# Identity products in TensorE's long waits, the context's high parts all on ScalarE, and a convolution norm that reads PSUM

## The edit

ScalarE makes all eight high parts of the next batch's context. Those of the second half are made at t = 4 right after the even head's probabilities, and GpSimd makes the four low parts of that half at t = 4 before the odd head's low probabilities. A new helper, `keep_running`, issues products of the identity with itself, whose results nobody reads, at seven places of TensorE's order. The convolution's norm reads its statistics from PSUM, in four banks; its transposes back are woven between the next blocks and the first three query products; the query products use two banks instead of four, in both layers. Because the norm after the convolution counts on `ln_y` no more, later waits on it are shifted by eight.

```diff
             def half_lo(n, c, i):
-                if c >= 2 and i == 1:
-                    wait_apart(pool, A.half_own, 2 * n + c - 1)
-                else:
-                    wait_apart(pool, A.half_hi, 6 * n + 4 * i + c + 1)
+                wait_apart(pool, A.half_hi, 8 * n + 4 * i + c + 1)
                 src, hi, lo = half_part(c, i)
                 nc.gpsimd.tensor_tensor(lo, src, hi, ALU.subtract).then_inc(A.half_lo, 1)
-            def half_own(n, c):
-                wait_apart(pool, A.late_b, 16 * (n + 1))
-                src, hi, _ = half_part(c, 1)
-                nc.gpsimd.tensor_copy(hi, src).then_inc(A.half_own, 1)
...
                     for t in range(PAIRS):                      # GpSimd
                         if t == 4 and not last:
-                            half_own(b + (NB - 1) * L, 2)
-                            half_own(b + (NB - 1) * L, 3)
+                            for c in range(C):
+                                half_lo(b + (NB - 1) * L, c, 1)
                         odd_probs_lo(L, b, t)
...
-                        if t == 4 and not last:
-                            for c in range(C):
-                                half_lo(b + (NB - 1) * L, c, 1)
...
                     for t in range(PAIRS):                      # ScalarE
                         even_probs(b, t)
+                        if t == 4 and not last:
+                            for c in range(C):
+                                half_hi(L, b + 1, c, 1)
...
-                        if t in (2, 4) and not last:
-                            half_hi(L, b + 1, 0, t // 2 - 1)
-                            half_hi(L, b + 1, 1, t // 2 - 1)
+                        if t == 2 and not last:
+                            half_hi(L, b + 1, 0, 0)
+                            half_hi(L, b + 1, 1, 0)
...
+            def keep_running(bank, n):                          # TensorE
+                for _ in range(n):
+                    nc.tensor.matmul(bank[:, 0:P], ident[:, :], ident[:, :], start=True, stop=True)
...
+                    if last:                                    # attention, before the output projection
+                        pe.wait_ge(A.k_lo, 8 * (b + 1 + NB * L))
+                        keep_running(psJ, 28)
                     pe.wait_ge(A.o_lo, b + 1 + (NB if L else 0))
...
                 for b in range(NB):
+                    if b == 4:
+                        keep_running(psJ, 24)
                     transpose_x(base + b, b)
...
-                    mm = three(bank4[u % 4][:, 0:HALF], ...)    # query products
+                    mm = three(q_bank[u % 2][:, 0:HALF], ...)
...
+            pe.wait_ge(conv_done, C * (NB + 1))                 # norm after the convolution
+            for b in range(4):
+                conv_transposed(b)
+            values(0, 0, 4)
+            transpose_x(LN_CONV, 0)
+            conv_transposed(4)
...
+                query(0, wqo, u)
+                if u < 3:
+                    transpose_x(LN_CONV + 5 + u, 5 + u)
...
+                if not cur:                                     # retention, its last round
+                    keep_running(psO, 20)
...
+            keep_running(bank4b[1], 8)                          # ahead of the retention
             retention_values(0)
+            keep_running(bank4b[1], 14)
             retention_scores(0)
...
+            keep_running(psO, 18)                               # ahead of layer 1's first keys
             for i in range(2):
                 keys(1, 0, 0, i, weights="wk1")
...
+            def conv_norm(b):                                   # VectorE
+                dve.wait_ge(ln_in, LN_CONV + b + 1)
+                norm_stats(LN_CONV + b, b % 2, conv_bank[b % 4][0:T, :])
+            def conv_apply(b):
+                norm_apply(LN_CONV + b, b % 2, conv_bank[b % 4][0:T, :], b)
```

More of the change, by code:

```diff
@@ L233, in decoder_kernel @@
         bank4 = [t[:, i:i + KA] for i in (0, KA) for t in psS]
+        conv_bank = [psO[:, :], psJ[:, :], psT[:, 0:KA], psT[:, KA:2 * KA]]
         def tx_at(n):
-            return (bank4[2 + n % 2] if n // NB == LN_FFN0 // NB else bank4[n % 4])[:, 0:C * T]
+            if n // NB == LN_CONV // NB:
+                return bank4[n % 2 * 2][:, 0:C * T]
+            if n // NB == LN_FFN0 // NB:
+                return bank4[2 + n % 2][:, 0:C * T]
+            return bank4[n % 4][:, 0:C * T]
+        q_bank = [bank4[1], bank4[3]]
         nraw = psS[0][0:T, KEYS + 2 * T:KEYS + 2 * T + 2]
@@ L260, in sems @@
             return namedtuple("Sems", names)(*[sem(prefix + n) for n in names.split()])
-        A = sems("att_", "ctx_in0 ctx_in1 more_in late_a late_b ctx_hi ctx_even ctx_odd half_hi half_own half_lo k_mm k_hi k_lo kd_out0 kd_out1 ks_in0 ks_in1 ks_in2 ks_in3 v_mm v_hi v_lo "
+        A = sems("att_", "ctx_in0 ctx_in1 more_in late_a late_b ctx_hi ctx_even ctx_odd half_hi half_lo k_mm k_hi k_lo kd_out0 kd_out1 ks_in0 ks_in1 ks_in2 ks_in3 v_mm v_hi v_lo "
                          "q_mm q_hi q_lo q_out0 q_out1 qs_in0 qs_in1 qs_in2 qs_in3 s_mm maxed nm_hi nm t_mm rows_set st_mm exped pt_hi lo_even lo_odd pv_mm "
@@ L590, in shift, with add_bias @@
                   .then_inc(A.shift, 1)
[L592 to L596, removed]
+            def add_bias(L, b, n, done):
+                if not (isinstance(n, int) and n == NB):
+                    wait_apart(pool, ln_y, n - NB)
+                nc.gpsimd.tensor_tensor(resid[:, 0, :], x_res[:, b, :], rows[:, :], ALU.add).then_inc(done, 1)
             def split_ffn0(n):
@@ L614, in batch @@
                                 half_lo(b + (NB - 1) * L, c, 0)
-                        if t == 4 and not last:
-                            for c in range(C):
-                                half_lo(b + (NB - 1) * L, c, 1)
                         if t == 6:
-                            add_bias(L, b, None, base + b, A.resid_done)
+                            add_bias(L, b, base + b, A.resid_done)
                         if L == 0 and last and t - 1 in FFN0_AT:
@@ L778, in half_hi @@
                 else:
-                    act.wait_ge(A.late_a, 16 * (n + 1))
+                    act.wait_ge((A.late_a, A.late_b)[i], 16 * (n + 1))
                 if c == 0:
@@ L783, in half_hi, with query_hi @@
                 nc.scalar.activation(hi, src, ACT.Copy).then_inc(A.half_hi, 1)
[L785 to L796, removed]
+            def query_hi(L, u):
+                n = 2 * C * L + u
+                act.wait_ge(A.q_mm, n + 1)
+                if u >= 2:
+                    act.wait_ge((A.q_out0, A.q_out1)[u % 2], 16 * (n // 2))
+                dst, src = qst[:, u % 2, 0, :], q_bank[u % 2][:, 0:HALF]
+                if L == 0:
+                    nc.scalar.activation(dst, src, ACT.Identity, bias=col("bq", u % C)).then_inc(A.q_hi, 1)
+                else:
+                    nc.scalar.activation(dst, src, ACT.Copy).then_inc(A.q_hi, 1)
             def keys_hi(L, b, g, i):
@@ L937, in _ @@
                 values_hi(0, 0, j)
[L938 to L944, removed]
+            values_hi(0, 0, 4)
+            transposed_hi(LN_CONV, 0)
+            transposed_hi(LN_CONV + 1, 1)
+            values_hi(0, 0, 5)
+            for b in range(2, 5):
                 transposed_hi(LN_CONV + b, b)
             act.wait_ge(A.mask_out, 16)
-            queries_hi(0)
+            for u in range(2 * C):
+                query_hi(0, u)
+                if u < 3:
+                    transposed_hi(LN_CONV + 5 + u, 5 + u)
             for i in range(2):
@@ L1076, in _ @@
                 values_hi(1, 0, j)
-            queries_hi(1)
+            for u in range(2 * C):
+                query_hi(1, u)
             for i in range(2):
@@ L1185, in keys_lo, with query_lo @@
                     nc.vector.tensor_tensor(lo, psJ[:, 0:kn], hi, ALU.subtract).then_inc(A.k_lo, 1)
[L1187 to L1195, removed]
+            def query_lo(L, u):
+                dve.wait_ge(A.q_hi, 2 * C * L + u + 1)
+                hi, lo, src = qst[:, u % 2, 0, :], qst[:, u % 2, 1, :], q_bank[u % 2][:, 0:HALF]
+                if L == 0:
+                    nc.vector.scalar_tensor_tensor(lo, src, col("bq", u % C), hi, ALU.add, ALU.subtract)\
+                      .then_inc(A.q_lo, 1)
+                else:
+                    nc.vector.tensor_tensor(lo, src, hi, ALU.subtract).then_inc(A.q_lo, 1)
             def values_lo(L, b, j):
@@ L1262, in add_residual @@
                     nc.vector.tensor_tensor(y[:, 0, :], psO[0:T, 0:D], resid[:, 0, :], ALU.add).then_inc(ln_y, 1)
-                    dve.wait_ge(ln_y, base + b + 1)
+                    dve.wait_ge(ln_y, base - NB + b + 1)
                 def batch(b, last, first=False):
@@ L1390, in _ @@
             values_lo(0, 0, 3)
[L1391 to L1401, removed]
+            def conv_norm(b):
[3 more added lines that the diff above has]
+                norm_apply(LN_CONV + b, b % 2, conv_bank[b % 4][0:T, :], b)
```

(75 more changed lines are left out.)

## The computation

```python
x = _layernorm(x + _L0_attn_ref(x, ...))        # convolution with a decaying complex filter, times x
x = _layernorm(x + _L0_xattn_ref(x, ctx, ...))  # 16 heads, keys and values from ctx
x = _layernorm(x + _L0_ffn_ref(x, ...))         # low-rank, gelu
x = _layernorm(x + _L1_attn_ref(x, ...))        # retention with rotary, group norm
x = _layernorm(x + _L1_xattn_ref(x, ctx, mask, ...))
x = _layernorm(x + _L1_ffn_ref(x, ...))         # ternary, gated, four wide products

def _L0_xattn_ref(query, bank, Wq, bq, Wk, bk, Wv, bv, Wo, bo):
    q = split_heads(query @ Wq + bq)
    k = split_heads(bank @ Wk + bk)
    v = split_heads(bank @ Wv + bv)
    attn = softmax(einsum('bhqd,bhkd->bhqk', q, k) / scale)
    out = einsum('bhqk,bhkd->bhqd', attn, v)
    return out.transpose(0, 2, 1, 3).reshape(B, -1, D) @ Wo + bo
```

## Baseline

| | |
|---|---|
| median of 3 runs | 2371.09 us (2369.63 to 2378.52) |
| profiled execution | 2373.31 us, its span 2371.5 us |
| PE busy | 2140.3 us, 90% |
| DVE, ACT, POOL busy | 1048.1 us (44%), 960.9 us (41%), 803.0 us (34%) |
| chain that ended last | PE 55%, DVE 4%, POOL 3%, ACT 3% |
| granted TensorE clock, mean | 0.937 |

### Profiler output for the unedited kernel

The page is one execution under the profiler, slowest core; times in us unless marked ns, Lnnn a source line. Parts: engine busy times, 40 slices in busy tenths (PEclk is TensorE's granted clock), DMA queues, the critical chain, the costliest instruction groups (busy, mean ns, idle before and its releaser), DMA issues.

```text
span 2371.5 us, 36464 instructions
## 1 busy us (share of the span) xinstructions
PE 2140.3 (90%) x12528; PEld 1972.1 (83%) x12528; DVE 1048.1 (44%) x1707; ACT 960.9 (41%) x1667; POOL 803.0 (34%) x665
## 2 busy tenths in 40 slices
PE   5799999999878797789999999979999999999997
PEld 4788878888767676778788888869999999999987
DVE  7455656556555486346555556646500003000032
ACT  3355545455552354255554555532222223111141
POOL 0334333234445433343323333222222222222234
PEclk9899999999779787999999999979999999999999
DMA  4455445445311100464544554311111111111123
GB/s 162 126 151 143 129 130 152 116 131 141 116 57 32 47 0 18 138 174 123 152 132 116 143 150 122 106 47 60 62 63 59 56 61 62 62 61 54 62 73 98
DMA packets 131162, 230.57 MB, mean 97 GB/s; under 512 B 40024, under 2 KB 84312, under 8 KB 130968
## 3 DMA queue, kind: packets, MB, share of 16 engines
q1 hardware_dynamic: 131096, 229.71, 33.4%
HBM read 174.12 MB, written 55.53 MB: 97 GB/s over the span
## 4 chain that ended last, share of the span: by engine, by line
PE 55%; DVE 4%; POOL 3%; ACT 3%; issue 2%; DMA 1%; SPq 0%; POOLq 0%; DVEq 0%; ACTq 0%
PE psS L319 11%; PE psS L321 11%; PE psS L320 11%; PE psO L1736 3%; PE psJ L319 2%; PE psJ L320 2%; PE psJ L321 2%; PE psT L319 2%; PE psT L320 2%; PE psT L321 2%; PE psS L1695 1%; PE psT L1722 1%; POOL cT_lo L544 1%; PE psO L319 1%; PE psS L1722 1%
## 5 line engine op out<-in xcount | busy, mean ns | idle before, releaser
L741 POOL TENSOR_TENSOR fw_lo<-raw,fw_hi 128x1024 fp32r<-128x1024 f32 x96 | 236.5, 2464 | 550.3 <-ACT fw_hi L1019 550.3
L319 PE MATMUL psS<-hid_hi,fw_hi 128*128 128x400 f32 x1152 | 397.8, 345 | 3.5 <-DVE hid_lo L1622 3.0
L321 PE MATMUL psS<-hid_hi,fw_lo 128*128 128x400 f32 x1152 | 398.9, 346 | 0.0
L320 PE MATMUL psS<-hid_lo,fw_hi 128*128 128x400 f32 x1152 | 398.5, 346 | 0.0
L556 POOL TENSOR_TENSOR pT<-p,pT 128x600 fp32r<-128x600 f32 x128 | 188.7, 1474 | 608.5 <-ACT pT L837 607.2
L1213 DVE TENSOR_REDUCE psS<-psS 100x1 f32<-100x722 f32 x256 | 234.7, 917 | 228.3 <-PE psS L1695 227.9
L319 PE MATMUL psJ<-cT_hi,wk_hi 128*128 128x362 f32 (+1 forms) x512 | 191.5, 374 | 92.3 <-POOL cT_lo L544 53.5
L1622 DVE TENSOR_TENSOR hid_lo<-h_act,hid_hi 128x800 fp32r<-128x800 f32 x32 | 38.9, 1281 | 530.1 <-ACT hid_hi L1108 530.1
L319 PEld LDWEIGHTS psS<-hid_hi,fw_hi 128*128 128x128 f32 x1152 | 217.1, 188 | 7.1 <-DVE hid_lo L1622 4.7
L321 PEld LDWEIGHTS psS<-hid_hi,fw_lo 128*128 128x128 f32 x1152 | 218.4, 190 | 0.0
L320 PEld LDWEIGHTS psS<-hid_lo,fw_hi 128*128 128x128 f32 x1152 | 217.0, 188 | 0.0
(11 more groups left out here) (306 smaller groups left out, 4530.5 us busy)
## 6 DMA issues: line engine op xcount, KB each, us to landing
kS<-k_parts SPq DMA_DIRECT2D x384, 180.5 KB
raw<-ffn_dram SPq DMA_DIRECT2D x96, 512.0 KB, 3.4
k_parts<-kst SPq DMA_DIRECT2D x64, 362.0 KB, 3.3
k_parts<-kst SPq DMA_DIRECT2D x64, 360.0 KB, 2.9
ctx_raw<-ctxT_dram SPq DMA_DIRECT2D x32, 361.0 KB, 3.8
qS<-q_parts SPq DMA_DIRECT2D x192, 50.0 KB, 2.5
q_parts<-qst SPq DMA_DIRECT2D x16, 400.0 KB, 2.7
ctx_late<-ctxT_dram SPq DMA_DIRECT2D x14, 362.0 KB, 4.4
```

The lines of the kernel that those rows point to most:

```text
L319: nc.tensor.matmul(out, st[0], mv_[0], start=first, stop=False)
L320: nc.tensor.matmul(out, st[0], mv_[1], start=False, stop=False)
L321: return nc.tensor.matmul(out, st[1], mv_[0], start=False, stop=last)
L741: nc.gpsimd.tensor_tensor(fw.lo[:, e, :], raw[:, e, :], fw.hi[:, e, :], ALU.subtract)\
```

## Timing with the edit

Run time went down by 4.4%.

The changed kernel takes 2270.32 us (2265.95 to 2272.02, four runs) against 2374.13 us for the kernel before in the same comparison: a ratio of 0.956, 95% interval 0.9534 to 0.9586, or 103.8 us less. The forecast was 2277 us, within 2252 to 2315 us.

What follows compares the result with a forecast made beforehand. The prediction took TensorE to bound both attention stages. It summed 80 us at the hand-overs, 8 us from identity products and 8 us from the convolution's norm to about 96 us saved, forecasting 2277 us, range 2252 to 2315 us.

Steps and rivals of the forecast that it cites:

- The long wait would vanish and no new one on ScalarE would come: TensorE's key products wait for the next batch's low parts, about 3.6 us at 14 hand-overs; forecast gone, low parts 4 us earlier.
- GpSimd causes it: At each hand-over GpSimd makes two high parts (0.93 us), passes the odd head's probabilities, and only then subtracts.
- The wait has a second price, the clock: After the idle stretch TensorE's clock stands at 0.50 from about 279 to 285 us, losing about 2.7 us per hand-over.
- The sum of both: Wait plus slow clock at 14 hand-overs in both attention layers: 14 x (3.6 + 2.7) = 88 us, 80 taken.
- The 8 us taken off: Taken from the 88 us, for small waits (maxima, query rows) that would come up as TensorE catches up.
- Identity products ahead of the projection and the transposes, some 8 us: Fillers in long waits before the last output projection and transposes keep the following clock up: 2 us at about four places.
- The convolution's norm, some 8 us: The norm loses a copy and its waits on two banks, and its transposes overlap the query products: some 8 us gained.
- Two query banks instead of four: Query products on two banks instead of four should cost little; no size given.

## Afterwards

### Why the prediction was right

**The main cause.** GpSimd's order of work held up the low parts of the next batch's context, and TensorE waited for them once per batch. With only those four subtractions put back behind the odd head's probabilities, the changed kernel took 2357.2 us instead of 2270.3 us: 86.9 of the 103.8 us hang on it. TensorE's waits for these parts were 53.5 us before, 54.8 us with the old order, and 3.2 us in the changed kernel. The new order works because ScalarE now has its first two high parts ready early; that this part is needed too is read from the trace of the kernel before and was not tried by a run.

**The long wait would vanish and no new one on ScalarE would come.** Right. ScalarE's four copies took 1.7 us of a stretch in which it had been idle 2.34 us, and its next key copy still waited 0.74 us for TensorE. The low parts were forecast about 4 us earlier; counted from ScalarE's key copy in pair 4 the last of them came 7.5 us later before (280.85 - 273.35) and 2.3 us later after (257.64 - 255.37), so 5.2 us earlier.

**GpSimd causes it by making two high parts itself, passing the odd head's probabilities, and only then subtracting.** Half right. The prediction named both and did not part them. With the two copies back on GpSimd but ahead of the probabilities the kernel took 2272.1 us, so the copies cost nothing that can be measured; the order did. With all high parts made early by ScalarE and only the subtractions in their old place, GpSimd stood idle 3.86 us, for 3.2 us of it with all four high parts at hand. And the prediction left out ScalarE's half of the cause: in the kernel before ScalarE, too, made its two high parts behind the odd head's probabilities, at 275.48 to 276.38 us, and GpSimd's subtractions began at 277.18 us, so GpSimd's own order alone could have gained little more than 1 us there.

**The wait has a second price, the clock.** Right in kind, too large in size. Behind the 3.7 us of idleness the granted clock had been 0.50, the 1.2 GHz level, for some 5 to 6 us of full work. With 15 identity products in that wait of the kernel before, the data came no sooner, the clock stayed at 1.00 and 29.2 us were gained, 2.1 us per hand-over against 2.7 forecast. The forecast took its 2.7 us from a single hand-over, at 279 us, and that was one of the slow ones: what took 6.2 us there took 4.9 us at others and 5.6 us on the mean of the 14, against 3.6 us at the full clock. The Trainium skill, "TensorE: Matmul & The Clock Gate", section "HAM oscillation — how this bites in real kernels", tells of a kernel whose recurring wait for data makes the clock fall anew in every tile, and of the cure, to restructure the loop. The trace agrees: 14 hand-overs, a slow stretch behind each in the kernel before, none in the changed one.

**The sum of both, 14 x (3.6 + 2.7) = 88 us, of which 80 were taken.** The 88 was nearer to the 86.9 us measured, in part by luck: the clock was put at 2.7 us and measured 2.1, while the wait was put too low, since the second half's products come 3.8 us earlier behind the first half's (3.32 us against 7.15 us), not 3.6. The two measured prices make 14 x (3.8 + 2.1) = 83 us. The 8 us taken off were for small waits that would come up as TensorE caught up; they hardly did. Its waits for the maxima went from 13.7 to 14.9 us, those for the query rows from 11.1 to 11.4 us.

**Identity products ahead of the projection and the transposes, some 8 us.** This term was the one most off, at about half of what was measured. Without any of them the kernel took 2286.8 us, about 15 us more than the 2272.1 us of the run beside it that had them. The prediction counted about four places of some 2 us; the change has six such calls, which run eight times, those around the retention among them (the description of the change counts seven places, one too many). Where in the kernel the 15 us lie stays open: two profiled executions that both had the identity products were 5.3 us apart at the last query product of layer 1, as far as the execution without them lay behind the slower of the two (5.0 us).

**The convolution's norm, some 8 us.** Near. The first transposed maxima come at 97.1 to 99.6 us in the four kernels with the new norm and at 105.9 and 106.4 us in the two with the old one, which is 7.9 us between the means. Two query banks instead of four cost TensorE one wait of 1.1 us in the whole run. No run put the old norm back, so the 7.9 us rest on this landmark, which itself moves by 2.5 us among the four. How much of them is the spared copy and how much the interwoven transposes was not tried.

The pieces, 86.9 + 15 + 7.9 = 110 us, are a little more than the 103.8 us measured; so they are not quite independent, and each is known to a few us only. The forecast came within 7 us of the measured time in part by luck: the hand-overs and the identity products were each put some 7 us too low, and about 6 us of that went where the pieces overlap.

### What to carry to other kernels

When an engine waits for a helper engine, look at what stands ahead of the needed work in the helper's own order before moving work to another engine: once the inputs were early, the old order kept the helper idle for 3.2 us with all of them ready, and four instructions in another place were worth 87 us while the moved copies were worth nothing measurable. Look also at when the inputs themselves are made: by the trace ScalarE's two had to come earlier too. Price an idle stretch of TensorE together with the slow clock behind it, here 2.1 us on top of 3.8 us. Dummy products in a wait buy back only the clock, and that only where the wait can't be removed: in the same wait they brought 29 us where the order brought 87.

### What the runs showed of the hardware that was not expected

The clock also fell where TensorE stood in no long wait. In the last batch of layer 0, where no next keys are projected, these are 10 us stretches of the kernel with GpSimd's copies put back (length, PE, PEld, DVE, ACT, POOL, clock, DMA, GB/s):

```profile
570.00:580.00 10.00, 9.38 (x59) 8.10 (x58) 6.88 (x15) 6.36 (x11) 5.06 (x4) 0.72 0.64 163
580.00:590.00 10.00, 9.59 (x49) 8.36 (x48) 4.71 (x9) 4.88 (x9) 2.92 (x2) 0.50 0.16 54
```

and of the changed kernel in the same stretch, with the same order of work on TensorE:

```profile
570.00:580.00 10.00, 8.77 (x72) 7.69 (x72) 7.90 (x15) 7.52 (x14) 5.52 (x5) 0.96 0.72 187
580.00:590.00 10.00, 8.62 (x63) 7.29 (x62) 4.66 (x10) 7.26 (x12) 5.52 (x4) 0.84 0.16 52
```

In the first, TensorE is busy for 9.59 of 10 us at a clock of 0.50, and none of its waits from 570 to 590 us is longer than 0.43 us. Part of that busy share is the slow clock itself, which stretches each product. The two executions differ here by the moment at which the clock fell: from the start of that batch's last key products (562.74 and 564.03 us) to the same transposed maxima (588.14 and 585.96 us) they take 25.40 and 21.93 us. What made the clock fall was not tried.

Identity products pay the slow clock too. In the changed kernel's timeline of TensorE, behind attention of layer 0, the first 28 begin at the 1.2 GHz level and take 8.40 us, 0.30 us each; the 24 a little later run at the full clock and take 5.55 us, 0.23 us each:

```profile
595.63 8.40 PE L1678 MATMUL psJ<-ident 128*128 128x128 f32 x56
605.25 0.48 PE L327 MATMUL psO<-wqo_hi,oT_hi 128*100 128x512 f32 x1 [1.22 <-DVE oT_lo L1299]
...
609.48 5.55 PE L1678 MATMUL psJ<-ident 128*128 128x128 f32 x48
```

Each product stands there as two records. The first group still ended 1.22 us ahead of the data, so it delayed nothing.
